# VectorE takes the folds of a group's first three streams, and the third pair of banks joins the experts one batch later

### Which function is being tuned?

```python
xn = _layernorm(x, axis=-1)
x = x + _L1_attn_ref(xn, ...) + _L1_ffn_ref(xn, ...)

# _L1_attn_ref, four times:
z = _layernorm_channels(h, ln_w[i], ln_b[i])
uf = jnp.fft.rfft(z, n=2 * Lz)                       # long convolution over the 512 tokens
y = jnp.fft.irfft(uf * kf, n=2 * Lz)[..., :Lz] + z * D_skip[:, None]
out = jnp.einsum('oh,bhl->bol', W, _gelu(y)) + bvec[None, :, None]
h = out[:, :Hh] * jax.nn.sigmoid(out[:, Hh:]) + h

# _L1_ffn_ref:
probs = jax.nn.softmax(xt @ router_w + router_b, axis=-1)
gate, idx = jnp.max(probs, axis=-1), jnp.argmax(probs, axis=-1)
out_all = jnp.einsum('th,ehd->ted', xt, expert_w) + expert_b[None, :, :]
y = gate[:, None] * out_all[token, idx]
```

### What was edited?

For the streams 0, 1 and 2 of a group (in the first layer only) both folds move from GpSimd's program to VectorE's: the second fold at the head of VectorE's turn, the first fold ahead of the layer statistics. GpSimd keeps all others. The expert chunks use the two pairs `z_ps` up to chunk 15 (before: up to 11), and then all three pairs in turn, so that chunk 31 falls on `w_ps` (before: on `z_ps[0]`). The waits of the first two forward transforms for the chosen and scaled experts shrink to the chunks that used their pair, and the first output projection waits for all.

```diff
+        T_THREE = 16
         def result_at(s, c):
             t = s * C + c
-            if t < 3 * C:
+            if t < T_THREE:
                 return results[t % 2], 2
-            return results[(t - 3 * C + 2) % 3], 0 if t == 3 * C else 3
+            return results[(t - T_THREE + 2) % 3], 0 if t == T_THREE else 3
...
+        def fold_first(eng, n, s, k):
+            eng_, handle = eng
+            handle.wait_ge(xh_done, at(n, 1, 3))
+            if not (isinstance(n, int) and n < -1):
+                handle.wait_ge(fold2_done, at(n, 1, 2))
+            eng_.tensor_tensor(fold1[:, 0], xh[:, 0:2], xh[:, 2:4], ALU.add)
+            eng_.tensor_tensor(fold1[:, 1], xh[:, 0:2], xh[:, 2:4], ALU.subtract).then_inc(fold1_done, 1)
+
+        def fold_second(eng, n, s, k):
+            eng_, handle = eng
+            cur = stream(s, -1) % 2
+            handle.wait_ge(fold1_done, at(n, 1, 2))
+            if not (isinstance(n, int) and n < 1):
+                handle.wait_ge(fwd_put, at(n, 1, 0))
+            eng_.tensor_tensor(fold2[:, cur, :, 0], fold1[:, :, 0], fold1[:, :, 1], ALU.add)
+            eng_.tensor_tensor(fold2[:, cur, :, 1], fold1[:, :, 0], fold1[:, :, 1], ALU.subtract).then_inc(fold2_done, 1)
+
+        by_vector = lambda k, ahead_: k is not None and k + ahead_ in (0, 1, 2)
...
 # GpSimd's turn (the four fold instructions stood here before)
-                    if live(k, -1):
+                    if live(k, -1) and not by_vector(k, 1):
+                        fold_second((nc.gpsimd, pool), n, s, k)
...
-                    if live(k, -2):
+                    if live(k, -2) and not by_vector(k, 2):
+                        fold_first((nc.gpsimd, pool), n, s, k)
...
 # VectorE's turn
+                    if live(k, -1) and by_vector(k, 1):
+                        fold_second((nc.vector, dve), n, s, k)
                     if live(k, 4):
...
                         self.finish(s4, k - 4 - (N_K - NS))
+                    if live(k, -2) and by_vector(k, 2):
+                        fold_first((nc.vector, dve), n, s, k)
                     if live(k, -4):
...
 # TensorE's turn
                         if k is not None and k < 2:
-                            pe.wait_ge(sel, at(self.grp, NS * C * E_DVE, NS * C * E_DVE))
-                            pe.wait_ge(scaled, at(self.grp, NS * C, NS * C))
+                            pe.wait_ge(sel, at(self.grp, NS * C * E_DVE, (NS * C - 2 + k) * E_DVE))
+                            pe.wait_ge(scaled, at(self.grp, NS * C, NS * C - 2 + k))
                             pe.wait_ge(lg_taken, at(self.grp, NS, NS))
...
+                        if k == 3:
+                            pe.wait_ge(sel, at(self.grp, NS * C * E_DVE, NS * C * E_DVE))
+                            pe.wait_ge(scaled, at(self.grp, NS * C, NS * C))
```

### What did one profiled run look like?

One profiled execution on the slowest core, in us unless ns is written; L12 is line 12 of the kernel. 1 busy time (PEld: TensorE's weight loads), 2 busy tenths in 40 slices (PEclk: granted clock), 3 DMA queues, 4 the chain that ended last, 5 costly groups with the idle time before them and its releaser, 6 DMA issues. The chain is left out here.

```text
span 1593.4 us, 32964 instructions
## 1 busy us (share of the span) xinstructions
PE 1401.1 (88%) x10474; PEld 877.3 (55%) x10506; DVE 1234.0 (77%) x3600; ACT 922.3 (58%) x1837; POOL 880.6 (55%) x1325
## 2 busy tenths in 40 slices
PE   0379899999999999999984998999997998999997
PEld 0355344444444443344432448888895447888885
DVE  7985787787777778887763776888886785888886
ACT  8863666666666777666663664444443664444442
POOL 0021444444444445444331788888873688888873
PEclk9999999999999999999996998999997998999998
DMA  3020122211111211111104000000001000000001
GB/s 126 0 77 7 49 55 55 54 47 53 47 39 48 53 53 50 40 50 49 48 9 129 27 28 1 2 1 1 1 15 34 7 1 1 2 1 1 2 8 47
DMA packets 70320, 52.54 MB, mean 33 GB/s; under 512 B 10049, under 2 KB 68673, under 8 KB 69826
## 3 DMA queue, kind: packets, MB, share of 16 engines
q1 hardware_dynamic: 70210, 51.18, 11.6%
HBM read 17.06 MB, written 8.39 MB: 16 GB/s over the span
## 5 line engine op out<-in xcount | busy, mean ns | idle before, releaser
L749 ACT ACTIVATE p_sb<-tile_ps 128x1024 f32<-128x1024 f32 x320 | 326.9, 1022 | 145.6 <-PE tile_ps L1259 145.6
L580 POOL TENSOR_SCALAR_AFFINE_SELECT p_sb<-p_sb 128x256 f32<-128x256 f32 (+1 forms) x448 | 192.3, 445 | 344.1 <-ACT p_sb L749 341.8
L1021 DVE CUSTOM_DVE_ANT_0 fill_ps<-fill_ps,mask_bf 128x512 f32<-128x512 f32 (+1 forms) x512 | 308.8, 647 | 42.2 <-PE fill_ps L1224 40.9
L1959 PE MATMUL z_ps<-fold,dft 128*128 128x128 f32 x1536 | 190.4, 283 | 15.1 <-POOL fold L1554 15.1
L1276 PE MATMUL o_ps<-p_sb,v_aug 128*32 128x512 f32 (+3 forms) x2048 | 193.2, 451 | 1.1 <-POOL p_sb L580 1.1
L1959 PEld LDWEIGHTS z_ps<-fold,dft 128*128 128x128 f32 x1536 | 184.5, 199 | 17.2 <-POOL fold L1554 13.5
L1015 DVE TENSOR_REDUCE mx<-fill_ps 128x4 f32<-128x1024 f32 (+1 forms) x128 | 122.0, 954 | 32.2 <-PE fill_ps L1229 29.3
L1561 POOL TENSOR_TENSOR yb<-yT,bias_y 128x512 f32<-128x512 f32 x64 | 84.7, 1323 | 111.3 <-DVE yT L1846 111.3
L1259 PE MATMUL tile_ps<-qs,ks 64*128 64x512 bf16 (+3 forms) x1024 | 125.9, 304 | 21.7 <-ACT p_sb L749 18.5
L1224 PE MATMUL fill_ps<-ks,qs 62*128 62x512 bf16 (+3 forms) x1024 | 134.2, 299 | 5.5 <-DMA ks<-parts 3.8
L1973 PE MATMUL w_ps<-wout,yg 128*128 128x256 f32 x512 | 133.6, 406 | 0.1
(11 more groups left out here) (207 smaller groups left out, 2879.7 us busy)
## 6 DMA issues: line engine op xcount, KB each, us to landing
qs<-parts SPq DMA_DIRECT2D x96, 128.0 KB, 2.5
ks<-parts SPq DMA_DIRECT2D x96, 128.0 KB, 2.5
x_sb<-in_x SPq DMA_DIRECT2D x16, 256.0 KB, 2.8
x_scratch<-x SPq DMA_DIRECT2D x16, 256.0 KB, 2.3
qs<-mrow SPq DMA_DIRECT2D x128, 4.0 KB
xin<-x_scratch SPq DMA_DIRECT2D x16, 128.0 KB, 2.2
xin<-x_scratch SPq DMA_DIRECT2D x32, 64.0 KB, 2.1
out<-res SPq DMA_DIRECT2D x16, 128.0 KB, 1.9
```

Source lines behind the costliest of these rows:

```text
L580: last = nc.gpsimd.affine_select(out=blk, in_=blk, compare_op=ALU.is_ge, fill=0.0, base=0, pattern=[[0, 4 if i == 4 else 2], [way, P]], ch ...
L749: nc.scalar.activation(p_sb[:, k % 2, i], tile_ps[:, :, :], ACT.Exp).then_inc(exped, 1)
L1021: last = nc.vector.tensor_tensor_reduce(src, src, mask_bf[:, qb % 2, S - width:S], 1.0, LOWEST, ALU.add, ALU.max, mx[:, g % 2, 2 * b + pr, ...
L1959: last = mm(z_ps[cur][:, col * P:(col + 1) * P], dft[:, block_, :], src, start=i == 0, stop=i == len(terms) - 1)
```

### How long did it take before?

| | |
|---|---|
| median of three runs | 1593.98 us |
| profiled execution, its own time | 1595.14 us |
| profiled execution, span of the trace | 1593.4 us |
| TensorE matmul busy | 1401.1 us (88%) |
| VectorE busy | 1234.0 us (77%) |
| ScalarE busy | 922.3 us (58%) |
| GpSimd busy | 880.6 us (55%) |
| mean granted TensorE clock | 0.968 of full speed |
| TensorE busy and granted clock, 960 to 980 us (seam of the first group) | 16.93 of 20 us, 0.83 |
| the same, 1320 to 1340 us (seam of the second group) | 15.30 of 20 us, 0.76 |
| the same, 1400 to 1500 us (steady turns) | 99.06 of 100 us, 1.00 |

### What was predicted before the run?

TensorE bounds both stages but starves at the seam for GpSimd's folds; about 4 us gained there, less the rotation's 0.81 us boundary, net 3.3 us per group, about 7 us over two groups: 1587 us, range 1580 to 1592.

### What happened to the run time?

New time over old: 1.0020, so close to no change.

The median went from 1593.73 us to 1596.11 us (21 runs each); the ratio to the kernel before is 1.0020, 95% interval 1.0014 to 1.0026. The change is 2 to 4 us slower where 7 us of gain were forecast. The profiled execution took 1596.09 us, its span is 1594.3 us. The page shows 18 us more VectorE work (1251.8 us, before 1234.0) and 15 us less on GpSimd (865.4 us, before 880.6).

A forecast was written before the change was run, and what follows sets the result against it.

The forecast's parts named there:

- What bounds the seam: Between expert and layer stage, TensorE starves for GpSimd's folds; the first transform then follows the experts, ending about 954.
- A 256-element operation costs it 0.42 us, so a pair about 0.8 us: VectorE's price for the folds moved to it, six pairs per group.
- The order of VectorE's program: At the seam VectorE also chooses and takes statistics, for which ScalarE's normalisation waits; second transform's fold put at about 956.
- its case on the slow side: Folds awaiting normalisation stall last experts; low clock through first inverse: 3 us lost per group, 1600 us; slower: 0.08.
- the first inverse transform at the full rate: At the seam, first inverse starts near 964, third forward near 966 to 967, against 970.78 before.
- The later rotation: In the expert stage, one more batch on two pairs of banks, whose boundary cost 0.81 us.
- the early release of the banks: Last chunk's new bank frees both forward banks earlier, so the first transform runs directly behind the experts.
- 4 us of gain: Per group at the seam: third forward transform near 966 to 967 instead of 970.78, before the rotation's cost.

### Why was the prediction wrong?

**Main cause.** Moving the folds to VectorE made VectorE's program the chain that sets the seam (the stretch from a group's last experts to its third forward transform, where the full pipeline begins), and lengthened it: the first fold of a stream was put ahead of the layer statistics, where it waits 1.61 us for ScalarE's normalisation, and its two halves then take 1.41 and 1.48 us beside GpSimd's sums instead of 0.43 and 0.42. The statistics, ScalarE's work behind them, the choice of the experts and the products of the first stream all come late: the products started at 962.55, before the change at 958.45. Two runs show both halves: with the first folds behind the statistics the changed kernel took 1588.57 us instead of 1596.11, with GpSimd's sums of the last two batches cut to one column (which leaves out part of the computation) 1588.94 us, with both remedies 1578.25 us (before: 1594 us). Beside this chain stands TensorE's clock: the first inverse transform ran at the low level, 4.88 us in the first group and 4.41 in the second instead of 2.68, and with spare matmuls, whose results are not used, in TensorE's gaps about 4 us of the kernel's time came back. The rest is the later rotation of the banks, below.

- **What bounds the seam: right.** The forecast said that TensorE starves there for GpSimd's folds, and that the first transform would follow the experts at full rate. It did, ending at 954.86 where about 954 was forecast; the second came at 958.06 instead of 956.
- **"A 256-element operation costs it 0.42 us, so a pair about 0.8 us": the term that was mis-sized.** The row behind it was an operation that reads one operand from PSUM. The fold reads two operands from SBUF. Alone it takes 0.43 us; started 0.14 us into a 1.26 us GpSimd sum it took 1.41 us, and the next one 1.48 us beside a sum of 1.32 us. The pair cost 2.8 us, and the twelve folds of a group 10.0 us, where the forecast's price makes 4.8. The last pair stood directly ahead of the products; the forecast had it at 960.5, and it ended at 962.63. The Trainium skill has a rule for this on the page "SBUF — State Buffer", section "SBUF: two separate sides": a VectorE operation with two SBUF inputs and a GpSimd operation that reads SBUF hold a shared pair of ports exclusively, for the whole instruction, and whoever comes second waits. The traces agree: the fold ended 0.29 us after the sum that it met, and with the sums cut to 0.21 us it met none and took 0.43.
- **The order of VectorE's program was seen, but not priced.** The forecast said that ScalarE waits for VectorE's statistics, and kept the stall of the last experts for its case on the slow side. It came: 1.75 us in each group, and ScalarE waited 4.14 us. With the folds behind the statistics the stall is gone and the first inverse starts at 963.38, not 965.81; the forecast was near 964.
- **The forecast took the first inverse transform at the full rate: the step that failed most.** It allowed 2 to 3 us from the inverse to the third transform. The earlier the two forward transforms ran, the longer TensorE then idled (3.20 and 4.80 us), and the granted clock over the inverse was 0.56 of full speed in the first group: 4.88 us instead of 2.68, all of it on the path. In the kernel before, the low clock fell on the forward transforms (4.54 and 5.19 us, granted clock 0.62 and 0.53) and the inverse ran at full rate. With spare matmuls in the two gaps the inverse took 2.78 us and the changed kernel fell from 1.0020 to 0.9994 of the time before, about 4 us. The forecast named the low clock through the first inverse only in its sentence on the slow side, together with the stall of the last experts. That sentence tells what happened, but slower had a chance of 0.08; it put the loss at 3 us per group, and 1.2 was measured.
- **The later rotation: its cost at the batches was about right, its benefit was not there.** The estimate was 0.81 us per group; the traces show 0.55 in the first and 0.8 in the second. But the early release of the banks that it pays for only moved the transforms ahead of work that was not ready. With the folds alone, without the rotation, the kernel took 0.9989 of the time before, against 1.0020 with both.
- **Sum.** Per group 4 us of gain were forecast up to the third transform. The inverse started 1.8 us later than forecast and ran 2.2 us longer: the 4 us are gone, and the rotation's cost remains. Measured by the seam (+0.25 us in both groups together) and the expert stage (+1.35) this makes +1.6 us in all; the medians differ by 2.4 us and the interval is 2.2 to 4.1 us. The rest is not resolved, as single executions of either kernel scatter by 6 to 8 us. TensorE was indeed full afterwards, so a shift at the seam does reach the end: both remedies together shortened the two seams by 17.2 us against the kernel before, lost 1.4 us to the rotation, and the median fell by 15.7 us.

What stays open: why, with both remedies, the clock stayed full over the first group's inverse transform and fell within the second's, and whether the rotation alone costs anything (its ratio of 1.0009 has an interval down to 0.9999).

### What carries over to other kernels?

When work moves to another engine, price it there with the operands that it has and with what its neighbour does at that time, and place it behind everything that others wait for: 0.43 us of fold became 1.41 beside a GpSimd sum, and its wait for an input held up statistics for which ScalarE stood still 4.14 us. Bringing an operation forward on TensorE brought nothing here, as what follows it did not come forward too: the idle time moved behind it (4.80 us), and the low clock onto the next transform (4.88 us instead of 2.68), where nothing hides it. Two remedies that look like cures of one delay can be two delays in a row: they gained 7.5 and 7.2 us alone and 17.9 us together.

### What did the runs show of the hardware?

- VectorE's 128x256 addition or subtraction of two SBUF operands took 0.39 to 0.43 us alone and 1.41 to 1.49 us beside a GpSimd addition of 1.26 to 1.33 us. GpSimd lost too: its 128x256 sum took 0.90 us instead of 0.73 and its 128x128 sum 0.70 instead of 0.46 where a fold ran beside them. VectorE's choices, which read one operand from PSUM, kept their 0.34 us beside a 1.27 us sum in the kernel before.
- TensorE's granted clock was back at full rate for the inverse when the stretch ahead of it held two transforms without a gap (7.69 us, folds alone), and was low when the same work lay earlier with gaps of 3.20 and 4.80 us around the second one. Spare matmuls in these gaps kept it up (1.00 over the inverse). With both remedies, two transforms without a gap at the full clock (5.52 us) were followed by a wait of 2.54 us in either group, and the inverse behind it took 2.79 us in the first and 4.19 in the second.
- A float32 128x128 matmul is listed as two instructions and took 0.22 us at the full clock (24 of them 5.36 us from the first start to the next transform).
